# Expert 0's last chunk placed behind expert 7, ranking counts with the one-hot tile stationary, and all expert weights resident

### What is the reference?

```python
def _route(tokens, router_w):                       # T = 2048 tokens, E = 8
    capacity = int(math.ceil(T / E * 1.25))         # 320
    probs = softmax(tokens @ router_w.T)
    top1_idx, top1_prob = argmax(probs), max(probs)
    order = jnp.lexsort((-top1_prob, top1_idx))
    ...                                             # rank of a token within its expert's group
    keep = rank_in_group < capacity
    return jnp.where(keep, top1_idx, 0)             # dropped tokens fall back to expert 0

for e in range(E):
    h = relu(tokens @ W1[e] + b1[e])                # 128 -> 512
    y = h @ W2[e] + b2[e]                           # 512 -> 128
    out = out + jnp.where((final_e == e)[:, None], y, 0.0)
x = x + out
```

### Which lines change?

The count of a compare becomes two products per half instead of eight: the one-hot tile (128 x 32, its last 24 columns zero) is stationary and the marks move, 512 columns at a time, so that the counts lie with the experts on partitions. `evacuate` copies them from PSUM to SBUF on VectorE, `turned` brings them back to tokens on partitions with four products on TensorE, and `places` waits for those. Within the compares stand 2 steps of expert 0 in place of 6. Its last chunk (4 hidden and 16 output products) is computed behind expert 7's output. `x` gets the first three chunks' share at the old place and the last one's behind `yg` of expert 7. All weights are loaded once, during attention.

```diff
+BLOCKS = [(0, 8, 2, 0), (8, 16, 3, 0)]
+BUSY = (9, 21)
+LAST = NCH - 1
+GR = 32
...
-        ohb = sb("ohb", [P, NT, E], BF16)
+        ohb = sb("ohb", [P, NT, GR], BF16)
-        w1, w2 = sb("w1", [D, 2, FF]), sb("w2", [P, 2, FC * D])
+        w1, w2 = sb("w1", [D, E, FF]), sb("w2", [P, E, FC * D])
...
+            weights(0)
             for f in range(2):
                 sp.dma_start(ex_in[f][0:SLOTS, :], a["empty"]).then_inc(zeroed[f], 16)
                 sp.dma_start(ex_out[f][0:TOK, :], a["zeros"]).then_inc(zeroed[f], 16)
+                if f == 0:
+                    for e in range(1, E):
+                        weights(e)
...
-                weights1(2)
-                weights2(2)
-                for e in range(1, E - 2):
-                    weights1(e + 2)
-                    if e + 3 < E:
-
-                        sp.wait_ge(S["gt"], e)
-                        sp.wait_ge(S["number"], e)
-                        tokens(e + 3)
-                    weights2(e + 2)
+                for e in range(4, E):
+                    sp.wait_ge(S["gt"], e - 3)
+                    sp.wait_ge(S["number"], e - 3)
+                    tokens(e)
...
+                def evacuate(n):
+
+                    first, last, of, row = BLOCKS[n]
+                    rows = slice(GR * row, GR * (row + (last - first) // TPC))
+                    dve.wait_ge(S["count"], NT * (n + 1))
+                    V.tensor_copy(cntT[rows], bank[of][rows, :]).then_inc(S["count_v"], 1)
+
                 def places(n):
 
-                    h = slice(TPB * n, TPB * (n + 1))
-                    dve.wait_ge(S["count"], NT * (n + 1))
+                    first, last, of, _ = BLOCKS[n]
+                    h = slice(first, last)
+                    dve.wait_ge(S["count_T"], n + 1)
...
-                for u in range(NB * NT):
+                for u in range(len(BLOCKS) * NT):
                     compare(u)
-                    if u == NT + 2:
-                        places(0)
-                    if u == 31:
-                        y0(0)
-                places(1)
+                    if u >= NT and u % NT == 2:
+                        evacuate(u // NT - 1)
+                    if u >= NT and u % NT == 4:
+                        places(u // NT - 1)
+                evacuate(len(BLOCKS) - 1)
+                places(len(BLOCKS) - 1)
 
                 step(V.tensor_scalar(at_zero[:], nz[:], -1.0, 1.0, ALU.mult, ALU.add))
-                for c in range(1, NCH):
+                for c in range(LAST):
                     y0(c)
-                dve.wait_ge(S["ysb0"], NCH)
-                for t in range(NT):
-                    ins = V.scalar_tensor_tensor(x[:, t, :], y_sb[:, t, :], at_zero[:, t:t + 1], x[:, t, :], ALU.mult, ALU.add)
+                    dve.wait_ge(S["ysb0"], c + 1)
+                    ins = keep0(c)
                 ins.then_inc(S["x0"], 1)
...
-                dve.wait_ge(S["x0"], 1)
+                y0(LAST)
+                dve.wait_ge(S["ysb0"], LAST + 1)
+                keep0(LAST).then_inc(S["x0"], 1)
+                dve.wait_ge(S["x0"], 2)
                 for c in range(NCH):
                     xc = x[:, TPC * c:TPC * (c + 1), :]
                     dve.wait_ge(returned[c], 16 * (f + 1))
...
-                    for i in range(TPB):
-                        ins = mm(bank[2 + n][:, E * i:E * (i + 1)], before[:, u % 4, P * i:P * (i + 1)], ohb[:, t, :], start=t == 0 and i == 0, stop=t == NT - 1, skip_group_check=True)
+                    for g in range((last - first) // TPC):
+                        ins = mm(bank[to][GR * (row + g):GR * (row + g + 1), :], ohb[:, t, :], before[:, u % 4, CH * g:CH * (g + 1)], start=t == 0, stop=t == NT - 1, skip_group_check=True)
                     ins.then_inc(S["count"], 1)
+
+                def turned(n):
+
+                    first, last, of, row = BLOCKS[n]
+                    pe.wait_ge(S["count_v"], n + 1)
+                    groups = (last - first) // TPC
+                    rows = slice(GR * row, GR * (row + groups))
+                    pick = ident[rows, rows].rearrange("p (g e) -> p g e", e=GR)[:, :, 0:E]
+                    to = bank[of][:, 0:(last - first) * E].rearrange("p (g i e) -> p i g e", g=groups, e=E)
+                    for i in range(TPC):
+                        ins = mm(to[:, i], cntT[rows, P * i:P * (i + 1)], pick, start=True, stop=True, skip_group_check=True)
+                    ins.then_inc(S["count_T"], 1)
...
-                for u in range(NB * NT):
+                for u in range(len(BLOCKS) * NT):
                     counts(u)
-                    if u % 8 == 1 or u >= NT and u % 4 == 1:
+                    if u >= NT and u % NT == 2:
+                        turned(u // NT - 1)
+                    if u in BUSY:
                         expert0(done)
                         done += 1
-                for i in range(done, FC * (NCH + 1)):
+                turned(len(BLOCKS) - 1)
+                for i in range(done, FC * NCH):
                     expert0(i)
...
+                for k in range(FC):
+                    hidden0(FC * LAST + k)
+                for t in range(TPC):
+                    out0(LAST, t)
```

More of the change, by code:

```diff
@@ L137, in build @@
         before = ranking[:, TOK:2 * TOK].bitcast(BF16).rearrange("p (b t) -> p b t", b=4)
-        w1, w2 = sb("w1", [D, 2, FF]), sb("w2", [P, 2, FC * D])
+        cntT = ranking[:, 2 * TOK:2 * TOK + CH]
+        y_last = ranking[:, 2 * TOK + CH:2 * TOK + 2 * CH].rearrange("p (t d) -> p t d", d=D)
+        w1, w2 = sb("w1", [D, E, FF]), sb("w2", [P, E, FC * D])
         hT = hidden[:, 0:2 * TOK].rearrange("p (b c t) -> p b c t", b=2, c=FC)
@@ L167, in build @@
         f_sems = [{n: sem(f"{n}_{f}") for n in (
-            "logits", "lg", "exp_in", "exp", "prob", "prow_t", "prow", "prow_v", "before", "count", "slot", "scattered", "g_in0", "g_in1", "g_in2",
+            "logits", "lg", "exp_in", "exp", "prob", "prow_t", "prow", "prow_v", "before", "count", "count_v", "count_T", "slot", "scattered", "g_in0", "g_in1", "g_in2",
             "h0", "r0", "y0", "ysb0", "x0", "gt", "gT", "number", "h", "r", "y", "yg", "yg_out0", "yg_out1", "x")}
             for f in range(2)]
-        w1_in, w2_in = ([sem(f"{n}_loaded{b}") for b in range(2)] for n in ("w1", "w2"))
+        w_in = [sem("expert0_loaded"), sem("experts_loaded")]
+        ohb_clear = sem("ohb_cleared")
         returned = [sem(f"experts_returned{c}") for c in range(NCH)]
@@ L239, in _, with weights @@
                     constants(3 * (i - 6), 3 * (i - 5))
+            def weights(e):
+                sp.dma_start(w1[:, e, :], a["W1"][e]).then_inc(w_in[min(e, 1)], 16)
+                sp.dma_start(w2[:, e, :].rearrange("p (c d) -> p c d", c=FC), a["W2"][e].rearrange("(c p) d -> p c d", p=P)).then_inc(w_in[min(e, 1)], 16)
+            weights(0)
             for f in range(2):
@@ L266, in tokens @@
                         sp.dma_start(xg[0:m, b, j, :], ex_in[f][CAP * (e - 1) + at:CAP * (e - 1) + at + m, :]).then_inc(S[f"g_in{b}"], 16)
[L268 to L272, removed]
                 sp.wait_ge(S["scattered"], 16 * NT)
@@ L340, in _ @@
             nc.gpsimd.memset(base[:], 0.0)
+            nc.gpsimd.memset(ohb[:].rearrange("p t e -> p (t e)"), 0.0).then_inc(ohb_clear, 1)
             def maxima_parts(i):
@@ L365, in experts @@
                 for t in range(NT):
-                    if t % TPB == 0:
-                        pool.wait_ge(S["slot"], t // TPB + 1)
+                    for n, block in enumerate(BLOCKS):
+                        if t == block[0]:
+                            pool.wait_ge(S["slot"], n + 1)
                     nc.gpsimd.indirect_dma_start(ex_in[f], bass.IndirectOffsetOnAxis(ap=slot_i[:, t:t + 1], axis=0), xn[:, t, :], None).then_inc(S["scattered"], 16)
@@ L473, in relu0 @@
                     act.wait_ge(S["h0"], i + 1)
-                    nc.scalar.activation(hT[:, c % 2, k, :], bank[4 + k % 2], ACT.Relu, bias=b1[:, k:k + 1]).then_inc(S["r0"], 1)
+                    nc.scalar.activation(hT[:, c % 2 if c < LAST else 0, k, :], bank[4 + k % 2], ACT.Relu, bias=b1[:, k:k + 1]).then_inc(S["r0"], 1)
                 relu0(0)
@@ L479, in experts @@
                     nc.scalar.copy(prow[:, CH * c:CH * (c + 1)], bank[c]).then_inc(S["prow"], 1)
-                for i in range(1, FC * NCH):
+                for i in range(1, FC * LAST):
                     relu0(i)
@@ L493, in experts @@
                         gathered_T(e + 1)
+                for i in range(FC * LAST, FC * NCH):
+                    relu0(i)
             step(nc.scalar.activation(a_neg[:], a_log[:], ACT.Exp))
@@ L683, in experts @@
                 step(V.tensor_tensor(oh[:], oh[:], b3(best[:]), ALU.is_equal))
-                V.tensor_copy(ohb[:], oh[:])
+                dve.wait_ge(ohb_clear, 1)
+                V.tensor_copy(ohb[:, :, 0:E], oh[:])
                 dve.wait_ge(S["exp"], 1)
@@ L692, in y0, with keep0 @@
```

(77 more changed lines are left out.)

### What did one profiled run look like?

The page is one execution under the profiler, slowest core; times in us unless marked ns, Lnnn a source line. Parts: engine busy times, 40 slices in busy tenths (PEclk is TensorE's granted clock), DMA queues, the critical chain, the costliest instruction groups (busy, mean ns, idle before and its releaser), DMA issues.

```text
span 437.8 us, 10337 instructions
## 1 busy us (share of the span) xinstructions
PE 329.2 (75%) x4342; PEld 241.3 (55%) x4342; DVE 226.4 (52%) x638; ACT 178.4 (41%) x369; POOL 122.0 (28%) x147
## 2 busy tenths in 40 slices
PE   0765798888867787689999960680697689999940
PEld 0433466666645584467868750320684467777840
DVE  5369877777711617994171114238717993231112
ACT  4461167666774453013263311656252013264300
POOL 7321100000040230066214463600200066224460
PEclk9898579999998957589999995596556589999995
DMA  8999500120039300011235416000000011244316
GB/s 208 173 204 202 117 5 5 32 58 9 5 107 312 89 0 0 2 32 43 68 100 166 125 59 201 0 0 0 0 1 1 1 38 38 76 150 145 116 36 195
DMA packets 36446, 34.17 MB, mean 78 GB/s; under 512 B 6208, under 2 KB 31344, under 8 KB 36240
## 3 DMA queue, kind: packets, MB, share of 16 engines
q1 hardware_dynamic: 34032, 29.10, 25.5%
q0 software_dynamic: 2368, 4.41, 3.1%
HBM read 21.62 MB, written 9.86 MB: 72 GB/s over the span
## 4 chain that ended last, share of the span: by engine, by line
PE 51%; DVE 28%; ACT 9%; DMA 4%; issue 3%; POOL 2%; SPq 2%; POOLq 0%; DVEq 0%
PE psum L1080 7%; PE psum L1060 6%; PE psum L925 5%; PE psum L1013 5%; DVE stacks L713 5%; DVE stacks L711 4%; PE psum L871 4%; PE psum L1004 4%; ACT split L442 3%; DVE negm L590 3%; PE psum L884 3%; PE psum L838 3%; ACT xn L401 3%; PE psum L852 2%; PE psum L827 2%
## 5 line engine op out<-in xcount | busy, mean ns | idle before, releaser
L442 ACT ACTIVATE split<-psum 128x384 f32<-128x384 f32 (+1 forms) x128 | 54.1, 474 | 35.6 <-PE psum L884 35.5
L590 DVE TENSOR_REDUCE negm<-psum 128x4 f32<-128x768 f32 (+1 forms) x64 | 56.4, 918 | 15.6 <-PE psum L884 15.5
L373 POOL DMA_INDIRECT ex_out<-yg,number x42 | 39.4, 939 | 63.3 <-DVE yg L767 54.1
L368 POOL DMA_INDIRECT ex_in<-xn,slot_i x32 | 33.7, 1053 | 75.8 <-DVE slot_i L730 67.3
L474 ACT ACTIVATE stacks<-psum,b 128x512 f32<-128x512 f32 x32 | 22.0, 687 | 69.4 <-PE psum L1004 69.4
L871 PE MATMUL psum<-band,eye 64*64 64x256 bf16 x448 | 36.2, 311 | 15.8 <-ACT split L442 8.6
L827 PE MATMUL psum<-ident,xn 128*128 128x128 f32 x64 | 17.2, 422 | 38.9 <-ACT xn L401 38.9
L884 PE MATMUL psum<-stacks 64*64 64x192 bf16 (+1 forms) x1024 | 45.1, 262 | 0.2 <-issue 0.2
L491 ACT ACTIVATE stacks<-psum,b 128x320 f32<-128x320 f32 x56 | 29.5, 527 | 34.2 <-PE psum L1060 33.8
L1080 PE MATMUL psum<-w,stacks 128*128 128x128 f32 (+1 forms) x336 | 42.6, 280 | 0.0
L401 ACT ACTIVATE xn<-x,ln_shift,ln_rstd 128x128 f32<-128x128 f32 x64 | 26.3, 483 | 39.7 <-DVE ln_shift L555 39.5
(11 more groups left out here) (146 smaller groups left out, 497.0 us busy)
## 6 DMA issues: line engine op xcount, KB each, us to landing
w<-in_W SPq DMA_DIRECT2D x32, 256.0 KB, 3.1
stacks<-split SPq DMA_DIRECT2D x24, 128.0 KB, 4.2
stacks<-split SPq DMA_DIRECT2D x12, 256.0 KB, 6.7
ex_in<-in_empty SPq DMA_DIRECT2D x2, 1128.8 KB, 9.4
stacks<-ex_out SPq DMA_DIRECT2D x8, 256.0 KB, 3.7
xg<-ex_in SPq DMA_DIRECT2D x28, 64.5 KB, 2.1
x<-in_x SPq DMA_DIRECT2D x4, 256.0 KB, 3.4
stacks<-in_zero_row SPq DMA_DIRECT2D x2, 512.0 KB, 7.8
```

Source lines behind the costliest of these rows:

```text
L368: nc.gpsimd.indirect_dma_start(ex_in[f], bass.IndirectOffsetOnAxis(ap=slot_i[:, t:t + 1], axis=0), xn[:, t, :], None).then_inc(S["scattere ...
L373: nc.gpsimd.indirect_dma_start(ex_out[f], bass.IndirectOffsetOnAxis(ap=number[0:m, e, j:j + 1], axis=0), yg[0:m, e % 2, j, :], None).then_ ...
L442: nc.scalar.activation(prT[:, b % RING, c, 2 * r:2 * (r + 1), cols], got[:, :, cols], ACT.Exp).then_inc(exp_ok, 1)
L590: V.tensor_reduce(negm[:, (b // 2) % 2, b % 2, :, 2 * c:2 * (c + 1)], psum[:, 2 * (u % 2):2 * (u % 2) + 2, 0:2 * KEYS].rearrange("p r (g k ...
```

### How fast was the old version?

| | |
|---|---|
| time, median of 3 | 442.4 us |
| profiled execution: its own time / its span | 439.57 us / 437.8 us |
| busy: PE, DVE, ACT, POOL | 329.2, 226.4, 178.4, 122.0 us |
| 184 to 197 us (second half of the compares): PE, DVE busy; granted clock | 10.75, 12.76 us of 13; 0.78 |
| 197 to 218 us (rest of expert 0): PE busy; granted clock | 20.72 us of 21; 1.00 |
| 218 to 230 us (experts 1, 2): PE busy; granted clock | 11.70 us of 12; 1.00 |
| 230 to 255 us (experts 3 to 7): PE busy; granted clock | 25.00 us of 25; 1.00 |
| one step of expert 0 behind the compares: one hidden product (L1004) and one output product (L1013) | 0.86 + 0.89 us, one step every 1.75 us |
| last output product of expert 0 ends; first product of expert 1's tokens starts | 217.5 us; 217.56 us |
| relu of 128x512 on ACT (L474, f32 from PSUM) | 0.69 us |
| share of expert 0 into x (L746), 16 tiles | 4.29 us |

### What happened to the run time?

Run time went up by 2.6%.

The changed kernel takes 454.17 us (453.29 to 454.71, 4 runs) against 442.67 us for the one before: a ratio of 1.0256, 95% interval 1.0225 to 1.0286, so 11.5 us slower. The profiled execution took 454.47 us with a span of 452.7 us. Two runs further down fell into a second, slower state, one of the 19 of the kernel before (479.75 us) and one with late loads (459.49 us), and are left out of every comparison.

What follows compares the result with a forecast made beforehand. VectorE was taken to bound the compares, and TensorE without a gap the stretch behind them until expert 7 is done. 442.4 + 4.6 + 0.5 - 0.6 = 446.9 us; with a little hidden, 446.5, range 443.5 to 450.0.

Steps and rivals of the forecast that it cites:

- VectorE bounds the compares, so cheaper or dearer counts change little there: In the compares: VectorE was busy all 12.00 us of the stretch, TensorE 7.54, so the counts' cost matters little.
- A chain of count, copy and turning stands behind the last compare, so that TensorE's rest of expert 0 starts 2.3 us later in each layer: Behind the last compare: start at 202.0 us rather than 199.73, +4.6 us over both layers; turning products about 0.9 us.
- The stretch behind the compares keeps its 17.7 us: From compares to expert 1: 8 hidden and 12 output products remain either way, so only the start of the 17.7 us counts.
- The slots come later, but the scatter has about that much slack: On the way to the experts' tokens: slots come 2 us later, but the scatter has about that much slack.
- The moved chunk adds 0.5 us at the end of the first layer and nothing in the second: Behind expert 7: the chunk ends at 268.4 us, expert 7's way through DRAM at 267.85; +0.5 us, first layer only.
- Resident weights give back about 0.6 us together with the earlier numbers: In the expert layers: both together save about 0.6 us, little because TensorE hardly waited for either.
- The way to the other side: In the compares: six half-clock steps had delayed compares and last counts; lighter stretch repays evacuation and turning: 440.5 us; faster, 0.13.

### Why was the prediction wrong?

The prediction said 446.5 us, slower by 4.1 us (range 443.5 to 450.0); measured were 454.17 us, slower by 11.5. The direction and the place were right, the size was not.

**The main cause.** The change made each expert layer's way from the ranking to the experts longer, 10.0 us over both layers by the traces, in two parts that runs separated. With the counts in their old form and all else changed the kernel took 447.2 us: the new counts, whose results go through a copy and a turning one after the other behind the last compare, cost 7.0 us. With nothing changed but that all weights are resident it took 442.5 us: the moved chunk, with the fewer steps in the compares that go with it, costs the other 4.7 us. What the traces show for that part is TensorE at half clock for the first products behind the compares.

**VectorE bounds the compares, so cheaper or dearer counts change little there.** Half right. VectorE stayed busy 11.70 of 12 us in the first compares. But its copy of the first counts, 0.68 us, went into its own bound stretch, and a wait for a count of 0.30 us in layer 0 and 0.61 in layer 1 came with it: the compares took 29.2 and 29.5 us in place of 28.4 and 28.2.

**A chain of count, copy and turning stands behind the last compare, so that TensorE's rest of expert 0 starts 2.3 us later in each layer.** The mechanism was right. From the last compare's end to the first product of expert 0 it was 3.26 us in both layers against 0.66 before, 2.6 us more. The term that was too small is the turning, estimated at 0.9 us; it took 1.89 us at half clock. When six hidden products whose output nobody reads were put into the compares, the clock stayed up and the turning took 1.06 us. With the compares' added time, and 0.74 us gained in layer 0 and 0.17 lost in layer 1 ahead of them, the start moved by 2.7 and 4.0 us, 6.7 in all where 4.6 were forecast.

**The stretch behind the compares keeps its 17.7 us.** This is the step that failed. The number of products is the same, as the prediction counted, but they ran at another clock: 19.2 us in layer 0 and 19.7 in layer 1 where it was 17.8, together 3.3 us that the prediction put at nothing. The prediction took the granted clock of 1.00 behind the compares as given. Before, six steps of expert 0 stood within the compares and the clock was already full when they ended (1.00 from 197 us). With two steps left it was 0.66 in the last 11 us of the compares of layer 0 and 0.50 in the first 5 us behind them, and in layer 1 it was 0.50 in both. The old counts with two steps show the same: 0.50, then 0.52, then 1.00, and 20.7 and 19.8 us for the stretch. With the unread products in the compares the clock was 1.00 right behind them, and the stretch took 17.8 us again in layer 1 and 18.0 in layer 0, not counting 0.98 us of waiting for tokens. The Trainium skill puts it so, in "TensorE: Matmul & The Clock Gate", Part 1: "the default state is throttled, and activity releases the throttle". The rows agree: the first hidden product took 2.00 us and those after the rise 0.86 us.

**Was it then enough to keep the steps?** No, and this is what the experiments taught beyond the trace. With six steps in the compares and the old counts the clock was full behind the compares and 7 us less work on expert 0 was left, yet the kernel took 447.8 us, about as with two steps (447.2). Expert 1's tokens must pass eight scatters, their landing and the reading back; they came only 1.4 us earlier than in the kernel before, and TensorE waited 5.43 us for them; in that wait the clock fell, and 16 hidden products took 7.09 us rather than 4.5. The moved chunk had filled a stretch that other waits hold open. Where its work is missing from the compares, half clock follows them; where it is missing behind them, a wait follows, and half clock behind that. The same page of the Trainium skill describes the second form in "HAM oscillation — how this bites in real kernels", a wait for data that throttles TensorE so that the next piece starts cold; the trace agrees with 0.62 over the ten microseconds behind the wait.

**The slots come later, but the scatter has about that much slack.** Right with two steps in the compares: the slots of layer 0 stood 2.4 us later behind the start of the ranking products, and in the trace of the changed kernel TensorE did not wait for expert 1's tokens. With six steps and the new counts it did, 5.31 us, and 458.4 us resulted.

**The moved chunk adds 0.5 us at the end of the first layer and nothing in the second.** Right: the end of layer 0 became 0.3 us longer, 45.92 us against 45.60, measured from expert 3's tokens to the next norm's statistics, and the end of layer 1 0.1 us.

**Resident weights give back about 0.6 us together with the earlier numbers.** Resident weights alone gave nothing: 442.54 us against 442.56, ratio 1.0006 (0.9972 to 1.0041). No run shows the earlier numbers apart.

**The way to the other side, that the steps in the compares had delayed VectorE,** was there only in small: with the old counts and two steps instead of six the compares took 27.7 and 28.2 us against 28.4 and 28.2, expert 0's rest started 0.6 and 0.8 us earlier behind the start of the ranking products, and the time was 447.2 us all the same.

What stays open: 1.5 us of the 11.5 are not in the two lengths. The traces have 0.9 of them elsewhere: 0.3 and 0.1 at the ends of the layers and 0.5 between the layers, for which no run gives a cause. And the unread products, with which the clock came back, gave no faster kernel (455.6 us), so the price of the clock alone rests on rows at either level, not on a time. With the old counts and two steps, 0.82 us of layer 0 was a wait behind one long scatter of GpSimd (6.35 us), so not all that this trace adds is the clock.

### What carries over to other kernels?

Before work is moved out of a stretch, ask what bounds the stretch then: where a transfer ends at about the same time as the work did, little is gained. Here a TensorE that had idled for 5.4 us, or had been busy only half of the last compares, paid again in clock for the products behind. Price the first products behind such a stretch at half clock; here that lasted for 4 to 6 us of TensorE's work. A count or a sum whose result must change sides costs a serial chain through two engines, and its last instance lies on the path, so its price is above all the chain's latency (3.26 us here against 0.66) and not the busy time saved; the first instance lengthened the compares by 0.9 and 1.3 us besides.

### What did the runs show of the hardware?

- The granted clock rose late. With the old counts and two steps of expert 0 in the compares TensorE was busy all of the 6 us behind them and had 0.52 there, then 1.00.
- TensorE stood still for 1.8 to 4.1 us ("issue") near the end of attention in six of the eight traces: 2.80 us in the changed kernel, 2.25 with resident weights alone, 1.82 with the loads moved behind attention; it was 0.17 in the kernel before and 0.28 with the old counts. In those three it ran at half clock for the products behind it (1.91, 1.91 and 1.89 us for 36 of them, against 1.07 before). Moving the loads of the weights did not remove it, and no run shows its cause. The ranking products began 3.97 us later in the trace of the changed kernel than in that of the kernel before, and 3.41 later with resident weights alone, though the latter's times are those of the kernel before. With the old counts they began 2.86 later, with a stall of only 0.28 us, so the stall is not all of it. This is why the times and not the spans were compared.
- One of GpSimd's scatters in layer 0 took 6.35 us with the old counts and 6.48 us with the unread products in the compares, where its neighbours took 1 to 2 us. TensorE waited for tokens behind both (0.82 us, and 0.98 and 1.22 us). No run here shows why they took so long.
- A count of two 512-column products with 32 columns stationary was no cheaper for TensorE than one of eight 8-column products. Four counts in one burst took 1.04 us either way, but the new ones at full clock (185.48 us, after) and the old ones at half clock (181.88 us, before). One alone behind its compare took 0.61 us at half clock and 0.39 at full clock, against 0.38 and 0.35; and all counts together kept TensorE busy 30.5 us against 20.2.
